# Two routers of a transformer tower: normalised rows scaled on ScalarE, gate product by chunk, a search in small comparisons, and first gathers issued one stage later

## The chip, the cores and the metric

The kernel runs on one core of one Trainium2 chip, as one launch. The metric is the device time of that launch in microseconds, the median over repeated runs. The engines are TensorE (PE, with its weight loads as PEld), VectorE (DVE), ScalarE (ACT), GpSimd (POOL) and SyncE (SP), which run their own instruction streams and meet over semaphores; a queue's waits and drains are listed as PEq, DVEq, POOLq and so on.

## The reference

A token tower with two layers over 2 x 1024 tokens of 256 channels. The change concerns the routers of the two mixture-of-experts steps (layer 0: softmax over `x @ gate_w + gate_b`, top 2 kept with their probabilities; layer 1: as below). Everything else (embedding, softmax attention, the shared and routed experts, the Chebyshev attention) is computed as before.

```python
h = _L0_tok_ref(x, weight, scales)
h = h + _L0_attn_ref(_layernorm(h), ...)
h = h + _L0_ffn_ref(_layernorm(h), ...)
h = h + _L1_attn_ref(_layernorm(h), ...)
h = h + _L1_ffn_ref(_layernorm(h), ...)

def _L1_ffn_ref(x, gate_w, gate_up_w, down_w):
    probs = softmax(x @ gate_w.T)                     # 8 experts
    topw, sel = top_k(probs, 2)
    topw = topw / sum(topw)
    combine = sum(one_hot(sel, 8) * topw[..., None], axis=1)
    gu = einsum('th,efh->etf', x, gate_up_w)
    gate, up = gu[..., :1024], gu[..., 1024:]
    hact = up * gelu(gate, approximate=False)
    return einsum('eth,te->th', einsum('etf,ehf->eth', hact, down_w), combine)
```

## The kernel before, in words

Tokens lie on the 128 partitions, 16 tiles of 128 tokens (NT); a chunk is 4 tiles (512 tokens). The program is a row of blocks (`nc.Block`), one for each stage: attention with the embedding, router of layer 0, experts of layer 0, Chebyshev attention, router of layer 1, experts of layer 1. In a block each engine has its own list of instructions, written out by hand, and at the end of a block every engine drains and all of them meet; nothing of the next block starts before that. There is no planner: the order in each engine's list is the order of the work, and semaphores join the lists.

**A router's head** (`stage_router`, L724; layer 0 and 1 alike). TensorE multiplies by the output projection (`project_and_add`, L705) into all eight PSUM banks, two tiles a bank. VectorE's `norm_rows` (L122) goes chunk by chunk, one chunk ahead: add the projection to h (`add_projection`, L715, one instruction for each tile at L719), mean and variance (L132 to L137), then, once ScalarE has the square root (`norm_root`, L162), a Newton step for the reciprocal root (L143 to L148) and the normalised rows, `xw = (h - mean) * rstd`, one instruction for each tile (L150). TensorE transposes each tile (`transpose_rows`, L168) and ScalarE copies the transposed chunk from PSUM into xT (`keep_turned`, L180). When all four chunks are in xT, TensorE makes the gate product (L1056): 32 columns of weights, chunk c in column group c, k outside and c inside, so that four column groups follow each other. ScalarE copies the logits by expert (L849), TensorE turns them back (L1061), and VectorE goes on from L881 or L883 to the softmax and the two best experts (L884 to L928). TensorE counts how many tokens each expert has (L1080 to L1086); VectorE works out each token's slot (L947 to L966).

**Layer 0 behind that**: TensorE has the shared expert's up-projection (L1071) queued in front of the count, and VectorE's product with ScalarE's gate (L898) stands in front of the slots. POOL first adds a bias to h (L815), as soon as all rows are normalised, and after the slots are known scatters 32 tiles of rows to DRAM (L820). Its own table of the tiles' experts (`number_tiles`, L991 to L997 with `pack`, L977) follows the slots on VectorE.

**Layer 1 behind that** is a search: from the slots find, for every slot of the 39 sorted tiles, which token stands there. VectorE marks each assignment's tile (`at_tile`, L1009) and row (`at_row`, all 32 x 128 comparisons in one instruction, L1011) and numbers the tiles; POOL makes the two marks out of `at_tile` (L829, L833: the token's number within its tile of 128, and the tile's number); TensorE sums them by 32 products (L1093); VectorE reads the result (L1016 to L1022) into `row_ids`. SyncE waits for the tile table, then issues the gate/up weights of tiles 0 and 1 and one more expert's down weights (L799 to L804). POOL waits for `row_ids` and gathers the rows of tiles 0 to 3 (L840, helper L1118) by indirect DMA, and the block ends.

**Experts of layer 1** (`stage_experts`, L1140). For each of 39 tiles TensorE turns the gathered rows (L1415, waits for the gather of that tile), multiplies by gate and up (L1434, waits for that tile's weights), VectorE multiplies the halves (L1375), and TensorE multiplies by the down weights (L1460) one tile behind. Weights of tile j go to slot j mod 2, loaded by SyncE when tile j-2 is through (L1236 to L1239); POOL gathers tile j+4 and adds finished tiles to the output (L1276).

## Time and profile before

| what | value |
|---|---|
| runs | 1390.39 us median of 3 (1389.9 to 1390.62) |
| profiled execution | 1388.36 us, its span 1386.5 us |
| TensorE busy | 1218.5 us (88%) |
| VectorE busy | 706.9 us (51%) |
| ScalarE busy | 490.6 us (35%) |
| POOL busy | 251.3 us (18%) |
| TensorE's mean granted clock | 0.932 of full speed |
| first router | from 484.8 us to 583.9 us |
| second router | from 873.7 us to 946.6 us |

The profile is one execution; times in it are microseconds from the span's start. Busy shares are means over stages with different limits, so the stage is read, not the share: where the two routers stand, TensorE waits.

### The profile page before, as it was taken

The page shows a single profiled execution, that of the slowest core. Times are in us where ns is not written, and L with a number is a line of the kernel's source. Part 1 is how long each engine was busy: PE and PEld are TensorE (multiplying, and loading weights), DVE is VectorE, ACT ScalarE, POOL GpSimd, SP SyncE. Part 2 cuts the span into 40 slices and gives each one's busy share as a digit, 9 for nine tenths or more (in the row PEclk, how much of TensorE's full clock was granted, in tenths as well). Part 3 has the DMA queues.
Part 4 walks back from the last instruction along what each step waited for, and adds up shares of the span by engine and source line. Part 5 has one row for each costly group of instructions (what it writes and reads, how often), then busy time and mean ns, then how long its engine had stood idle before and what let it go on. Part 6 is the DMA issues. An engine that isn't in the chain of part 4 may idle for free. (4 is left out here: it accounts for less than half of the span.)

```text
span 1386.5 us, 22059 instructions
## 1 busy us (share of the span) xinstructions
PE 1218.5 (88%) x7532; PEld 741.8 (53%) x7533; DVE 706.9 (51%) x1310; ACT 490.6 (35%) x958; POOL 251.3 (18%) x254
## 2 busy tenths in 40 slices
PE   4989999999999979599954969726999999999996
PEld 2512333323333264355532423516999999999995
DVE  6797888878887065166638587660111111111111
ACT  1516777767777732033321634101111111111110
POOL 5020000000000005522324000030222222222221
PEclk9959999999999979799986989857999999999998
DMA  4644331330300041222233000525766666666661
GB/s 121 188 155 102 68 63 27 47 69 29 41 23 22 21 164 49 97 70 80 85 109 149 0 1 2 217 96 229 234 215 209 212 227 233 211 209 213 228 228 18
DMA packets 58062, 165.15 MB, mean 119 GB/s; under 512 B 8545, under 2 KB 38433, under 8 KB 51715
## 3 DMA queue, kind: packets, MB, share of 16 engines
q1 hardware_dynamic: 46326, 142.89, 31.7%
q0 software_dynamic: 11664, 21.32, 6.8%
q8 instruction: 43, 0.70, 0.2%
q14 instruction: 29, 0.24, 0.1%
HBM read 133.90 MB, written 31.20 MB: 119 GB/s over the span
## 5 line engine op out<-in xcount | busy, mean ns | idle before, releaser
L552 DVE TENSOR_REDUCE NM<-banks 128x1 f32<-128x1024 f32 x256 | 300.4, 1217 | 63.1 <-PE banks L598 62.3
L532 ACT ACTIVATE arena<-banks 128x512 f32<-128x512 f32 x512 | 266.4, 604 | 101.9 <-PE banks L629 99.6
L1434 PE MATMUL banks<-arena 128*128 128x128 f32 x2496 | 287.2, 276 | 1.2 <-DVE arena L1375 1.2
L1434 PEld LDWEIGHTS banks<-arena 128*128 128x128 f32 x2496 | 284.0, 193 | 1.4 <-ACT arena L1327 1.4
L1460 PE MATMUL banks<-arena 128*128 x780 | 182.5, 381 | 2.1 <-DVE arena L1395 1.1
L1375 DVE TENSOR_TENSOR arena<-arena,banks 128x1024 f32<-128x1024 f32 x39 | 47.6, 1221 | 264.8 <-PE banks L1434 264.8
L598 PE MATMUL banks<-arena 96*128 96x512 bf16 x512 | 170.9, 407 | 4.1 <-ACT arena L331 1.1
L629 PE MATMUL banks<-arena 99*128 99x512 bf16 x512 | 154.0, 387 | 4.0 <-issue 2.7
L1460 PEld LDWEIGHTS banks<-arena 128*128 128x128 f32 x780 | 142.1, 190 | 20.7 <-issue 4.0
L638 PE MATMUL banks<-arena 128*32 128x512 f32 x1024 | 146.4, 612 | 0.0
L1327 ACT ACTIVATE arena<-banks 128x256 f32<-128x256 f32 x78 | 29.4, 377 | 291.9 <-PE banks L1415 291.9
L629 PEld LDWEIGHTS banks<-arena 99*128 99x128 bf16 x512 | 40.3, 98 | 132.1 <-DVE NM L552 75.0
L598 PEld LDWEIGHTS banks<-arena 96*128 96x128 bf16 x512 | 48.4, 99 | 110.9 <-ACT arena L532 45.9
L1320 ACT ACTIVATE arena<-banks 128x512 f32<-128x512 f32 x78 | 42.3, 594 | 130.2 <-PE banks L1434 130.2
L1118 POOL DMA_INDIRECT arena<-rows,next_ids x35 | 34.4, 984 | 294.6 <-DVE next_ids L1354 294.6
L174 PE MATMUL banks<-const,xw 128*128 128x128 f32 x128 | 24.9, 354 | 64.1 <-DVE xw L150 64.1
L1425 PE MATMUL banks<-arena 128*128 x156 | 76.6, 615 | 0.0
L1395 DVE TENSOR_SCALAR arena<-banks,arena 128x256 f32<-128x256 f32 x39 | 18.9, 484 | 104.0 <-PE banks L1460 104.0
L1276 POOL DMA_INDIRECT out_rows<-arena x39 | 61.8, 1585 | 48.8 <-DVE arena L1395 38.4
L1415 PE MATMUL banks<-const,arena 128*128 128x128 f32 x156 | 31.5, 285 | 31.9 <-PEq L766 29.8
L174 PEld LDWEIGHTS banks<-const,xw 128*128 128x128 f32 x128 | 19.2, 178 | 69.2 <-DVE xw L150 49.1
L1259 POOL DMA_INDIRECT parts<-arena x39 | 37.8, 970 | 100.1 <-DVE arena L1395 100.1
(187 smaller groups left out, 1136.4 us busy)
## 6 DMA issues: line engine op xcount, KB each, us to landing
arena<-in_gu SPq DMA_DIRECT2D x39, 2048.0 KB, 7.7
arena<-qk_parts SPq DMA_DIRECT2D x96, 128.0 KB, 5.0
arena<-in_dn SPq DMA_DIRECT2D x8, 1024.0 KB, 11.7
qk_parts<-arena SPq DMA_DIRECT2D x16, 384.0 KB, 3.1
arena<-rows SPq DMA_DIRECT2D x39, 136.0 KB, 2.1
rows<-const SPq DMA_DIRECT2D x7, 680.0 KB, 3.4
arena<-in_w SPq DMA_DIRECT2D x1, 4608.0 KB, 17.8
arena<-parts SPq DMA_DIRECT2D x8, 512.0 KB, 8.0
```

What stands on the lines that cost most here:

```text
L174: ins = nc.tensor.transpose(mem.ps[:, bank(c) + k, (i % 4) * P:(i % 4 + 1) * P], source(i, k), mem.ident)
L532: nc.scalar.activation(mem.e[:, u % 4, j * N:(j + 1) * N], mem.ps[:, pair_of(unit_mod(s, qb, u)).start + j, :], ACT.Exp).then_inc(exp_done, 1)
L552: nc.vector.tensor_reduce(mem.NM[:, qb, mb:mb + 1], mem.ps[:, pair, :], AX.XY, ALU.max, negate=True).then_inc(ms_free, 1)
L598: ins = nc.tensor.matmul(mem.ps[:, pair.start + kh, :], QO[0:KROWS, s, hh, q0:q0 + P], KO[0:KROWS, s, hh, kh * N:(kh + 1) * N], start=True ...
L629: nc.tensor.matmul(mem.ps[:, bank + j, :], KO[0:KMAX, s, hh, kc * P:(kc + 1) * P], QO[0:KMAX, s, hh, qb * N:(qb + 1) * N], start=True, sto ...
L638: ins = nc.tensor.matmul(mem.ps[32 * hh:32 * hh + 32, 6 + qb, :], mem.vst[:, s, kc, hh, :], mem.e[:, u % 4, j * N:(j + 1) * N], start=(kc ...
L1276: nc.gpsimd.indirect_dma_start(out=acc, out_offset=bass.IndirectOffsetOnAxis(ap=meta[:, (s - LAG) % 4, NE:NE + 1].bitcast(U32), axis=0), i ...
L1320: ins = nc.scalar.activation(g[:, p, q * N:(q + 1) * N], mem.ps[:, GU[0] + q, :], ACT.Gelu)
L1375: nc.vector.tensor_tensor(hT[:, p, :, :].rearrange("p c t -> p (c t)"), g[:, p, :], mem.ps[:, GU[1]:GU[1] + 2, :].rearrange("p a b -> p (a ...
L1425: ins = nc.tensor.matmul(mem.ps[:, GU[p], :], xgT[:, p, k, :], w[:, k, :], start=(k == 0), stop=(k == KD - 1))
L1434: ins = nc.tensor.matmul(at, mem.gu[:, p, k, f * P:(f + 1) * P], xgT[:, p, k, :], start=(k == 0), stop=(k == KD - 1))
L1460: ins = nc.tensor.matmul(mem.ps[:, Y, 0:D], hT[:, p, c, :], w2[:, c, :], start=(c == 0), stop=(c == FT - 1))
```

## The change

Four things are rewritten in the routers; the last also touches the experts of layer 1.

1. In chunks 0 to 2 VectorE no longer writes the normalised rows. It makes `shift = -mean * rstd` (one 128x4 instruction), and ScalarE writes `xw = rstd * h + shift` tile by tile. The last chunk stays on VectorE. ScalarE copies its transposed half k=0, VectorE the half k=1. The projection is added for two tiles at a time.
2. TensorE makes the gate product of a chunk as soon as its xT is there, behind the next chunk's transposes, in halves of 256 tokens; the logits by expert are copied in halves by ScalarE and VectorE. One of the two sums of masks goes.
3. Layer 1's search: ScalarE makes the token marks, VectorE the tile marks (behind the numbering of the tiles), and `at_row` is 32 comparisons with a bf16 row of numbers (made once, at the start); TensorE starts each of its 32 products when its own comparison is done. POOL has no part in it.
4. POOL issues the gathers of tiles 0 to 3 at the start of the experts' block. SyncE loads only tile 0's gate/up weights in the router; tile 1's wait in the experts' block until the fourth gather has landed. All six down weights that were left are loaded at the router's start.

Semaphores that both routers use are now one each (counting on), which changes their values only. The diff, cut:

```diff
 norm_rows:
+        if scale_ready is not None and c < NT // 4 - 1:
+            nc.vector.scalar_tensor_tensor(mem.shift[:, g], mem.mv[:, g, 0], -1.0, mem.rstd[:, g],
+                                           ALU.mult, ALU.mult).then_inc(scale_ready, 1)
+            return
         for i in range(4 * c, 4 * c + 4):
             nc.vector.tensor_scalar(mem.xw[:, i, 0:D], mem.h[:, i, :], mem.mv[:, i, 0:1], mem.rstd[:, i:i + 1],
...
+def scale_rows(nc, act, mem, use, c, scale_ready, xn_ready):
+    act.wait_ge(scale_ready, (use // 2) * (NT // 4 - 1) + c + 1)
+    for i in range(4 * c, 4 * c + 4):
+        nc.scalar.activation(mem.xw[:, i, 0:D], mem.h[:, i, :], ACT.Identity, bias=mem.shift[:, i:i + 1],
+                             scale=mem.rstd[:, i:i + 1]).then_inc(xn_ready, 1)
...
-def root_and_keep(nc, act, mem, use, turned, xT_ready):
+def root_scale_keep(nc, act, mem, use, scale_ready, xn_ready, turned, xT_ready):
+    last = NT // 4 - 1
     norm_root(nc, act, mem, use, 0)
+    norm_root(nc, act, mem, use, 1)
+    scale_rows(nc, act, mem, use, 0, scale_ready, xn_ready)
     for c in range(NT // 4):
-        if c + 1 < NT // 4:
-            norm_root(nc, act, mem, use, c + 1)
-        keep_turned(nc, act, mem, c, turned, xT_ready)
+        if c + 2 <= last:
+            norm_root(nc, act, mem, use, c + 2)
+        if c + 1 < last:
+            scale_rows(nc, act, mem, use, c + 1, scale_ready, xn_ready)
+        keep_turned(nc, act, mem, c, turned, xT_ready, ks=range(KD) if c < last else (0,))
...
 stage_router, sync:
-                for e in range(NE - DN_EARLY - 1):
+                for e in range(NE - DN_EARLY):
                     load_down(sp, mem, io, e)
...
-                for j in range(2):
-                    load_gate_up(sp, mem, io, tile_expert(nc, sp, word, j + 1), j)
-                for e in range(NE - DN_EARLY - 1, NE - DN_EARLY):
-                    load_down(sp, mem, io, e)
+                load_gate_up(sp, mem, io, tile_expert(nc, sp, word, 1), 0)
                 sp.wait_ge(rows_out, 16)
...
 gpsimd:
-                pool.wait_ge(tile_known, 1)
-                nc.gpsimd.tensor_tensor(marks[:, :, 0, :], at_tile, ...)
-                for k in range(TOP_K):
-                    nc.gpsimd.tensor_tensor(marks[:, k * NT:(k + 1) * NT, 1, :], ...)
-                pool.wait_ge(rows_out, 16)
-                pool.wait_ge(ids_ready, 1)
-                for j in range(4):
-                    gather_rows(nc, mem, mem.row_ids[:, j:j + 1], j)
...
 scalar:
-            act.wait_ge(by_expert, 1)
-            nc.scalar.activation(lgT, mem.ps[:, 3, :], ACT.Copy).then_inc(by_expert_kept, 1)
+            act.wait_ge(by_expert, 2 * layer + 1)
+            nc.scalar.activation(lgT[:, 0:N // 2], mem.ps[:, 0, 0:N // 2], ACT.Copy).then_inc(by_expert_kept, 1)
...
+            else:
+                act.wait_ge(tile_known, 1)
+                nc.scalar.activation(marks[:, :, 0, :], at_tile, ACT.Copy,
+                                     scale=mem.const[:, K_TOK:K_TOK + 1]).then_inc(marked, 1)
...
 vector:
+            dve.wait_ge(turned, 2 * last + KD)
+            nc.vector.tensor_copy(mem.xT[:, KD - 1, last * N:(last + 1) * N],
+                                  mem.ps[:, 2 * last + KD - 1, :]).then_inc(last_kept, 1)
...
+            dve.wait_ge(by_expert, 2 * layer + 2)
+            nc.vector.tensor_copy(lgT[:, N // 2:N], mem.ps[:, 1, 0:N // 2]).then_inc(by_expert_kept, 1)
...
-            link(nc.vector.tensor_tensor(mem.mask_bf[:, :], mem.mask[:, 0, :], mem.mask[:, 1, :], ALU.add))
-            nc.vector.tensor_tensor(mem.mask[:, 2, :], mem.mask[:, 0, :], mem.mask[:, 1, :], ALU.add).then_inc(mask_ready, 1)
+            nc.vector.tensor_tensor(mem.mask_bf[:, :], mem.mask[:, 0, :], mem.mask[:, 1, :], ALU.add).then_inc(mask_ready, 1)
...
-                nc.vector.tensor_tensor(at_row, const[:, None, K_J:K_J + P].broadcast_to([P, NS, P]),
-                                        row_f[:, :, None].broadcast_to([P, NS, P]), ALU.is_equal).then_inc(row_known, 1)
                 number_tiles()
                 nc.vector.memset(mem.r2[:, :], 0.0).then_inc(tab_ready, 1)
+                dve.wait_ge(tile_known, 1)
+                nc.vector.tensor_tensor(marks[:, :, 1, :].rearrange("p (k i) j -> p k i j", k=TOP_K), ...,
+                                        ALU.mult).then_inc(marked, 1)
+                for n in range(NS):
+                    nc.vector.tensor_scalar(at_row[:, n, :], mem.j_bf, row_f[:, n:n + 1], None,
+                                            ALU.is_equal).then_inc(row_known, 1)
                 dve.wait_ge(found_ready, 1)
...
 tensor:
+            def rate(c):
+                pe.wait_ge(xT_ready, 2 * c + 2 if c < last else 2 * c + 1)
+                if c == last:
+                    pe.wait_ge(last_kept, layer + 1)
+                for b in range(2):
+                    t0 = c * N + b * (N // 2)
+                    for k in range(KD):
+                        ins = nc.tensor.matmul(mem.ps[32 * c:32 * c + 32, b, 0:N // 2], gate[:, k, :],
+                                               mem.xT[:, k, t0:t0 + N // 2], start=(k == 0), stop=(k == KD - 1))
+                    if c == last:
+                        ins.then_inc(by_expert, 1)
+            turn(0)
+            for c in range(NT // 4):
+                if c + 1 < NT // 4:
+                    turn(c + 1)
+                rate(c)
...
-                pe.wait_ge(row_known, 1)
-                pe.wait_ge(marked, 1 + TOP_K)
+                pe.wait_ge(marked, 2)
                 for n in range(NS):
+                    pe.wait_ge(row_known, n + 1)
...
 stage_experts, sync:
-                    if not fixed(j) or 2 <= j < n_tiles:
-                        sp.wait_ge(gu_ps, PRODUCTS_1 * j - PRODUCTS_1)
+                    if not fixed(j) or 1 <= j < n_tiles:
+                        if fixed(j) and j == 1:
+                            sp.wait_ge(loaded[3], 16)
+                        else:
+                            sp.wait_ge(gu_ps, PRODUCTS_1 * j - PRODUCTS_1)
                         load_gate_up(sp, mem, io, of(0), s % 2)
...
 gpsimd:
             if layer == 1:
+                for j in range(4):
+                    gather_rows(nc, mem, mem.row_ids[:, j:j + 1], j)
                 pool.wait_ge(mem.acc_in, 16 * (T // N + 1))
```

## Rows read from the trace of the kernel before

**Rows 1.** The chain that ended last, in order of time: start us, us, what.
```profile
...
946.62 0.68 PE banks L1415 x2
...
959.01 7.38 PE banks L1434 x64
...
```

**Rows 2.** The second router's block (L766): POOL's drains, ns min/median/max, first and last start.
```profile
...
L766 POOLq DRAIN  x2: 2667/7161/11655, 580.8 to 934.7; - x2
...
```

**Rows 3.** Timeline, end of the second router: start us, us, engine, line, operation.
```profile
...
932.48 0.20 DVE L1022 SCALAR_TENSOR_TENSOR row_ids<-arena 128x39 int32<-128x39 f32 x1
...
933.50 1.04 POOL L1118 DMA_INDIRECT arena<-rows,row_ids  x1 [4.24 <-DVE row_ids L1022]
...
937.36 0.95 POOL L1118 DMA_INDIRECT arena<-rows,row_ids  x1 [0.30 <-issue]
...
```

**Rows 4.** DMA issues from 925 to 950 us: the first gathers, median us to landing.
```profile
...
arena<-rows,row_ids POOLq DMA_INDIRECT x4, 8.5
```

**Rows 5.** Gathers (L1118), then gate/up loads (L1136), whole run: issue to landing.
```profile
...
DMA to landing us min/median/max: 2.8/3.0/8.8
...
DMA to landing us min/median/max: 7.4/7.7/13.7
```

**Rows 6.** Timeline, the second router's search.
```profile
...
920.10 4.42 DVE L1011 TENSOR_TENSOR arena<-const,arena 128x4096 bf16<-128x4096 f32 x1
...
931.68 0.24 DVE L1016 COPY arena<-banks 128x78 f32<-128x78 f32 x1 [1.20 <-PE banks L1093]
...
```

**Rows 7.** Busy time by stretch: PE, PEld, DVE, ACT, POOL; then TensorE's clock.
```profile
...
485.00:488.00 3.00, 3.00 (x16) 3.00 (x16) 0.00 (x0) 1.08 (x2) 0.00 (x0) 0.50 0.38 63
488.50:490.00 1.50, 1.50 (x16) 1.41 (x13) 0.00 (x0) 1.50 (x4) 0.00 (x0) 1.00 1.06 360
851.20:860.00 8.80, 8.80 (x168) 3.23 (x176) 7.82 (x7) 0.77 (x1) 0.00 (x0) 1.00 0.02 4
901.30:904.60 3.30, 3.30 (x16) 0.57 (x16) 0.00 (x0) 0.00 (x0) 0.00 (x0) 0.50 0.00 0
...
```

**Rows 8.** Timeline, the second router's head; xN counts the instructions merged.
```profile
...
887.63 1.04 PE L174 MATMUL banks<-const,xw 128*128 128x128 f32 x8
...
890.05 1.38 DVE L150 TENSOR_SCALAR xw<-h,mv,rstd 128x256 f32<-128x256 f32 x4
...
897.84 1.09 ACT L184 ACTIVATE xT<-banks 128x512 f32<-128x512 f32 x2 [2.93 <-PE banks L174]
...
898.35 1.97 PE L174 MATMUL banks<-const,xw 128*128 128x128 f32 x8 [0.33 <-DVE xw L150]
...
901.27 0.20 PEld L1056 LDWEIGHTS banks<-xT,gate 128*32 128x32 f32 x8 [1.36 <-ACT xT L184]
901.28 3.60 PE L1056 MATMUL banks<-xT,gate 128*32 128x512 f32 x16 [0.96 <-ACT xT L184]
...
906.37 0.29 DVE L883 COPY lg<-banks 128x128 f32<-128x128 f32 x1 [6.98 <-PE banks L1061]
...
```

**Rows 9.** Groups of instructions, shapes apart, by engine (ScalarE, then VectorE): busy us, mean ns.
```profile
...
L1316 ACT ACTIVATE arena<-arena 128x256 f32<-128x256 f32 x39 | 16.2, 416 | 28.4 <-DVE arena L1367 28.4
...
L859 ACT ACTIVATE arena<-banks,b_shared 128x512 f32<-128x512 f32 x8 | 5.1, 684 | 26.3 <-PE banks L1071 26.3
...
L859 ACT ACT_TABLE_LOAD x1 | 1.3, 1283 | 4.4 <-PE banks L1071 4.4
...
L1395 DVE TENSOR_SCALAR arena<-arena 128x256 f32<-128x256 f32 x39 | 13.8, 353 | 6.1 <-DVE arena L1390 5.8
...
```

**Rows 10.** Timeline, the first router.
```profile
...
517.01 8.84 POOL L815 TENSOR_TENSOR h<-h,arena 128x4096 f32<-128x4096 f32 x1 [67.74 <-DVE xw L150]
...
532.96 1.41 DVE L898 SCALAR_TENSOR_TENSOR arena<-banks,b_shared,arena 128x512 f32<-128x512 f32 x2 [0.69 <-ACT arena L859]
...
537.58 0.09 DVE L992 MEMSET tf<- 128x42 f32 x1
...
540.01 0.17 DVE L987 CAST tab<-words 128x10 int32<-128x10 f32 x1
...
```

More of the change, by code:

```diff
@@ L117, in step_counter, with norm_rows @@
     return link
-def norm_rows(nc, dve, link, mem, use, prepare, follow, xn_ready, ahead=1):
+def norm_rows(nc, dve, link, mem, use, prepare, follow, xn_ready, ahead=1, scale_ready=None, xn_last=None):
     stats_done, means_done, var_ready, sd_ready = mem.norm_sems
@@ L712, in project_and_add, with add_projection @@
         ins.then_inc(done, 1)
-def add_projection(nc, dve, mem, projected, h_ready, c):
-    for i in range(4 * c, 4 * c + 4):
-        dve.wait_ge(projected, 2 * (i // 2) + 2)
-        nc.vector.tensor_tensor(mem.h[:, i, :], mem.ps[:, i // 2, (i % 2) * D:(i % 2 + 1) * D],
-                                mem.h[:, i, :], ALU.add).then_inc(h_ready, 1)
-    dve.wait_ge(h_ready, 4 * c + 4)
+def add_projection(nc, dve, mem, projected, h_ready, c, layer):
+    for n in (2 * c, 2 * c + 1):
+        dve.wait_ge(projected, NT * layer + 2 * n + 2)
+        rows = mem.h[:, 2 * n:2 * n + 2, :]
+        nc.vector.tensor_tensor(rows, mem.ps[:, n, :].rearrange("p (i c) -> p i c", i=2), rows,
+                                ALU.add).then_inc(h_ready, 1)
+    dve.wait_ge(h_ready, NT // 2 * layer + 2 * c + 2)
 def stage_router(nc, mem, io, sem, layer):
@@ L746, in stage_router @@
     assert a.at <= (mem.w1_at if layer == 0 else mem.gu_at)
-    acc, gate, gate_in = mem.acc[layer], mem.gate, sem(t + "gate_in")
-    projected, h_ready = sem(t + "projected"), sem(t + "h")
+    acc, gate = mem.acc[layer], mem.gate
     step, xn_ready, turned, xT_ready = (sem(t + n) for n in ("step", "xn", "turned", "xT"))
-    by_expert, by_expert_kept = sem(t + "by_expert"), sem(t + "by_expert_kept")
+    scale_ready, xn_last, last_kept, by_expert, by_expert_kept = mem.router_sems
+    gate_in, projected, h_ready, logits, shifted, exped, mask_ready, counted, slots_ready = mem.router_once
     use = 1 + 2 * layer
-    logits, shifted, exped, mask_ready, counted, slots_ready = (
-        sem(t + n) for n in ("logits", "shifted", "exped", "mask", "counted", "slots"))
     if layer == 0:
@@ L938, in _ @@
                     shared_act(0, f)
-            dve.wait_ge(counted, 1)
+            dve.wait_ge(counted, layer + 1)
             j128 = const[:, K_J128:K_J128 + NT]
@@ L1894, in build_tower @@
         mem.acc_in = sem("acc_in")
+        mem.router_once = tuple(sem("c_" + n) for n in (
+            "gate_in", "projected", "h", "logits", "shifted", "exped", "mask", "counted", "slots"))
+        mem.router_sems = tuple(sem("c_" + n) for n in ("scale", "xn_last", "last_kept", "by_expert", "by_expert_kept"))
         mem.chunk_in = [sem(f"chunk_in{c}") for c in range(T // N)]
```

78 lines of the change are left out of this document (39 added, 39 removed).

## The prediction

> **What bounds the kernel now.** I read first the chain of waits that ended last, in order of time. It reaches back only to 946.62 us, the second expert stage's first TensorE instruction, and from there TensorE runs without gaps to the end [rows 1]. So whatever moves 946.62 moves the end one for one, and whatever makes tile 1's first product (959.01) wait would cost as much. The question is what stands before 946.62 and before the same point of layer 0.
>
> Backwards from there: all engines leave the router block together, and the last to leave is POOL, whose drain lasts 11.66 us and ends at 946.4 [rows 2]. The row numbers were ready at 932.68; POOL issued the first four gathers from 933.50 to 938.3 [rows 3], and these landed 8.5 us after issue [rows 4], while a gather's median is 3.0 [rows 5]. So 13.94 us lie between the last answer of the search and the first TensorE instruction. In front of it is the search: VectorE's comparison of all 128 rows holds 920.10 to 924.52, and behind it and POOL's marks the found numbers are read at 931.68 [rows 6]. In front of that is the router's head, VectorE's chain of four chunks, then the gate product and the logits at 906.37 [rows 8]. Layer 0 has the same head; behind it TensorE's shared up-projection and ScalarE's gate set when VectorE goes on (532.96, behind ScalarE) [rows 10], then 32 scatters by POOL.
>
> **The change part by part**, in the times of layer 1.
>
> *Head, VectorE.* In chunks 0 to 2 the four scalings (1.38 together [rows 8]) go to ScalarE and leave one 128x4 product, some 0.1. Chunk 1's scaling stood at 890.05, so with chunk 0's 1.3 gone its shift is ready at 888.85. The additions by pairs save under 0.2 a chunk more, which I don't count.
>
> *Head, ScalarE.* One scaling out of SBUF with two per-partition operands is not in the trace. ScalarE's SBUF activation of 256 elements takes 0.416, its 512 with a per-partition bias 0.684 [rows 9]; between these I take 0.6 for the last and 0.5 for each before it, 2.1 a chunk. Chunk 1 is scaled from 888.9 to 891.0, chunk 0's two evictions (1.09 [rows 8]) end at 892.1; root 3 and chunk 2's scaling (shift at 893.1) end at 895.2, chunk 1's evictions at 896.3. Root 3 is done before VectorE asks for it, so nothing queued behind the new waits is late.
>
> *Head, TensorE.* Before, four column groups took their products side by side: four passes of 512 columns, 3.60 in all [rows 8], at 0.50 of the clock [rows 7]. Now each chunk stands alone in its group: 8 pieces of 256 columns in series, 3.45 a chunk at the low level (1.2 GHz), 1.75 at 2.4. Four chunks are 13.8 or 7, where 3.6 stood. Only the last was exposed before; now TensorE is the path from 892.1. The transposes of a chunk cost 1.04 at the upper level and 1.97 at most at the lower one [rows 8]. If the clock falls as it did before, chunk 0's product (to 895.6) and chunk 2's transposes (to 897.3) are slow and the rest fast: product 1 to 899.05, transposes 3 to 900.1, products 2 and 3 to 903.6. If it stays up, ScalarE's evictions pace it: product 1 from 896.4, transposes 3 to 899.2, products to 902.65. From its end to the logits took 906.37 less 904.88, 1.5; the copy by halves on two engines makes it 1.3. Logits at 904.9 or 903.95, a gain of 1.45 or 2.4: I take 1.9, since the engine is a little busier than in the trace, where it fell. That a quarter of the array holds the clock is in the trace: with 32x32 pieces alone it was 1.00 from 851.2 to 860 [rows 7].
>
> *Layer 0* gets these 1.9 whole, and no more: one mask sum fewer and POOL's addition out of the way (it runs from 517.01 for 8.84 [rows 10]) are hidden by the shared up-projection, which sets 532.96. VectorE's new PSUM copy of the last half chunk meets that addition. If it waited for it (to 522.0), it would cost some 3; I take nothing, as the copy has no second SBUF input.
>
> *Layer 1's mask:* one 128x128 operation less, 0.3 (as L883's shape [rows 8]).
>
> *Search.* Removed: 11.58 from 920.10 to 931.68 [rows 6]. In its place: numbering of the tiles undisturbed, 2.7 (537.58 to 540.18 in layer 0, with one memset [rows 10]); POOL's mark product on VectorE, 1248 elements at the 1.08 ns of L1011's 4096, with a start 1.45; 32 comparisons of 128 elements; TensorE's last product 0.3, its others follow one by one. ScalarE's marks run beside the numbering and are covered. A small comparison is not in the trace: below, L1011 itself is 4.4 for as many elements; above, L150's 1.38 for four is 0.345 each, 11.0. The nearest is L1395 out of SBUF with one per-partition operand, 0.353 for 256 [rows 9]; with 128 fewer at 1.08 ns it is 0.215, and 32 are 6.9. Sum 11.35, gain 0.2. The Trainium skill (VectorE: DVE Perf Modes, "The perf-mode tier table" and "The TRN2 errata") gives this operation, bf16 in SBUF, four elements a cycle, 58 + 32 cycles: an estimate of 3.0 for the 32, and by it the whole would come to 1372.7. The same formula gives L1395 0.194 where the trace has 0.353, so I go by the row.
>
> *Gathers.* The block now ends behind VectorE. Its last result reached 932.68; I take 0.3 for the meeting of the engines (an estimate: from the drain's end at 946.4 to 946.62 it was 0.2), and the 0.82 from there to POOL's first issue that it needed before [rows 3]. At the median of 3.0 [rows 5] TensorE starts 4.1 behind the row numbers, not 13.94. Tile 1's gather is issued 1.3 later, which delays its transposes by 0.25. Gain 9.5. What is late next: tile 1's weights now wait for the fourth gather. Counted from the first issue: fourth issue 3.86 later [rows 3], landed 6.9, SyncE's issue 7.3, weights landed at the median of 7.7 [rows 5] 15.0. TensorE wants them 3.0 plus 959.01 less 946.62 plus 0.25 behind, at 15.6. Just covered; the maximum of 13.7 would cost 5.4. Tile 0's weights are asked for before the small comparisons and land before TensorE's start. The sixth down weight moves ahead of the stores on SyncE's queue, 1 MB more long before anyone reads it: nothing.
>
> *Start of the program:* one more 128x128 conversion while VectorE waits for the embedding: nothing.
>
> **Sum:** 1.9 + 1.9 + 0.3 + 0.2 + 9.5 = 13.8. The profiled execution took 1388.36 (span 1386.5), so 1374.6 by its own time; the median shown is 1390.39, 2.0 above it, and carries over to **1376.6**.
>
> **Rivals.**
> *The first loads stay slow.* The gathers take 8.5 as before, or tile 1's weights 13.7: 5.5 of the 9.5 are lost, **1382.1**. For it: gathers beside weight loads took 8.5 [rows 4]. Against: one 2 MB load is then in flight, not two and a down weight, and it ends about as the gathers begin. Chance 0.12.
> *Costly small comparisons:* 32 at L150's 0.345, 11.0 in place of 6.9, **1380.7**. Chance 0.08.
> *The low clock through all gate products.* A run of 3.45 at the low level, broken by transposes, four times: 13.8 + 2 x 1.75 from 892.1 and a slow tail put the logits at 911.2, a loss of 4.8 a router where I count 1.9 of gain: 13.4 back, **1390.0**, no change. Against it: transposes alone (485 to 488 at 0.50, 488.5 to 490 at 1.00) raised the clock [rows 7]. The Trainium skill (TensorE: Matmul & The Clock Gate, "Part 4: PE-mode transpose") has it that transposes don't count as work for the clock, which is this rival; by that rule the sum is 0.4, by the rows 13.8, and the rows disagree with the rule. Chance 0.06.
> *ScalarE's new function needs a table of its own:* five loads of 1.28 (as L859's table load [rows 9]) a router, 12.8, **1389.4**, the change's gain all but gone. It is not in the trace; copies beside the square root need none. Chance 0.02.
> *Slower: the products in series don't hide their weight loads.* Place: TensorE between 892 and the logits. In one column group a piece's weights may have to wait until the piece before is through: 0.20 [rows 8] for each of 32 pieces a router, 6.4, on top of the low clock. For two routers 12.8, on 1390.0, is **1402.8**. It decides from about 0.05 a piece on. For it: the products now have no other group to run beside. Against: before, the loads stood inside a pass of 0.86 without lengthening it. Chance 0.04.
>
> **How the numbers follow.** The forecast has 0.68, its own range 1372 to 1380 (head 1.45 to 2.4 a router, comparisons 4.4 to 8). The range that should hold 8 in 10 reaches to the first two rivals and, below, to cheap comparisons and a held clock: **1371 to 1385**. A measurement of this kernel can tell about 0.2%, 2.8 us. Faster: 0.68 + 0.12 + 0.08 = 0.88. Same: 0.06 + 0.02 = 0.08. Slower: 0.04.
>
> **What would show it.** POOL's drain in the second router ends at once; its first gather starts about 1.1 behind the last search result and lands in 3; TensorE starts some 4 behind it. VectorE's 32 comparisons take 0.2 each and TensorE's products follow them; numbering takes 2.7 with no POOL beside it. Twelve scalings stand on ScalarE in each router, 0.5 apart; the gate product's last chunk ends near 903 less layer 0's gain; the clock is at 1.00 by the second chunk. A late start with POOL idle, a gap before tile 1's first product, or 0.50 through all four products would make me wrong.

## The result, and the profile after

| | before | after |
|---|---|---|
| median of the first series of runs, us | 1390.14 (1386.21 to 1390.62, 4 runs) | 1365.8 (1365.37 to 1372.53, 4 runs) |
| ratio after to before, 95% interval | | 0.9848 (0.9823 to 0.9874) |
| profiled execution, us (span) | 1388.36 (1386.5) | 1366.1 (1364.3) |
| TensorE's mean granted clock | 0.932 | 0.951 |

The forecast was 1376.6 with a range of 1371.0 to 1385.0. The direction was right, the size was not: the time lies 5 us under the range. In two later series of runs, each beside its own runs of before, the changed kernel ran at 1367.89 (6 runs, ratio 0.9867, 0.9847 to 0.9887) and at 1368.01 (4 runs, 0.986, 0.9836 to 0.9884).

**The second expert stage's start.** The timeline of the changed kernel from the last answer of the search on, for [rows 1, 3]:

```profile
...
919.61 0.24 DVE L1032 COPY arena<-banks 128x78 f32<-128x78 f32 x1 [0.34 <-PE banks L1128]
...
920.40 0.20 DVE L1038 SCALAR_TENSOR_TENSOR row_ids<-arena 128x39 int32<-128x39 f32 x1
921.59 1.05 POOL L1153 DMA_INDIRECT arena<-rows,row_ids  x1 [184.20 <-POOLq L784]
...
924.48 0.69 PE L1455 MATMUL banks<-const,arena 128*128 128x128 f32 x2 [4.90 <-DMA arena<-rows,row_ids]
925.46 0.95 POOL L1153 DMA_INDIRECT arena<-rows,row_ids  x1 [0.30 <-issue]
...
926.31 8.72 PE L1474 MATMUL banks<-arena 128*128 128x128 f32 x64
...
936.43 7.38 PE L1474 MATMUL banks<-arena 128*128 128x128 f32 x64 [1.19 <-DVE arena L1415]
...
```

TensorE now starts 3.88 us behind the row numbers (920.60 to 924.48) where it stood 13.94, and it waits for one gather, not for the end of a block. Tile 1's product (936.43, was 959.01) waits for VectorE, not for weights. The next two views are the DMA issues from 905 to 945 us, for [rows 4], and POOL's drains at the block's end, for [rows 2]; of its two drains the second router's is the short one, 47 ns, now that no gather stands in front of it:

```profile
...
arena<-rows,row_ids POOLq DMA_INDIRECT x4, 2.8
```

```profile
...
L784 POOLq DRAIN  x2: 47/1357/2667, 574.5 to 867.2; - x2
...
```

**The search**, timeline, for [rows 6]: the numbering ends first, the weights of tile 0 are asked for at 913.83 (the line merges this request with tile 1's, at 928.43), then come the 32 comparisons with TensorE's products beside them.

```profile
...
908.55 1.46 DVE L1019 TENSOR_TENSOR arena<-const,arena 128x1248 f32<-128x1248 f32 x1
...
912.63 1.44 DVE L1024 TENSOR_TENSOR arena<-arena,const 128x1248 bf16<-128x1248 f32 x1
...
913.83 14.96 SPq L1171 DMA_DIRECT2D arena<-in_gu  x2
...
913.98 5.29 DVE L1029 TENSOR_SCALAR arena<-j_bf,arena 128x128 bf16<-128x128 bf16 x32
...
914.38 5.20 PE L1128 MATMUL banks<-arena 128*128 128x78 bf16 x32 [9.91 <-DVE arena L1029]
...
```

**The head of the second router**, timeline of TensorE, then ScalarE's scaling of one chunk, for [rows 8]:

```profile
...
885.34 1.91 PE L1083 MATMUL banks<-xT,gate 128*32 128x256 f32 x8 [0.52 <-ACT xT L196]
887.18 1.82 PE L186 MATMUL banks<-const,xw 128*128 128x128 f32 x8
889.53 1.91 PE L1083 MATMUL banks<-xT,gate 128*32 128x256 f32 x8 [0.52 <-ACT xT L196]
891.38 1.09 PE L186 MATMUL banks<-const,xw 128*128 128x128 f32 x8
892.40 2.83 PE L1083 MATMUL banks<-xT,gate 128*32 128x256 f32 x16
...
```

```profile
...
886.44 2.08 ACT L176 ACTIVATE xw<-h,shift,rstd 128x256 f32<-128x256 f32 x4 [0.87 <-DVE shift L150]
...
```

Three things are about as forecast: four scalings take 2.08 (2.1 forecast), no table is loaded for them, and a chunk's product at the upper clock takes 1.91 (1.75 forecast). One is not: the last two chunks' products together take 2.83 and not two times 1.75.

**Where the 22.2 us between the two profiles are.** Both timelines cut at the same events; the rows for the kernels of the experiments come from their timelines in the same way. "Head" is from the projection's first product to VectorE's first read of the logits; "search" from the tile comparison (L1009 before, L1019 after) to the read of the found numbers; "start" from VectorE's last row-number operation to TensorE's first product behind it.

| kernel | router 1's projection starts at | head 1 | from there to router 2's projection | head 2 | search | start |
|---|---|---|---|---|---|---|
| before | 491.32 | 32.70 | 349.72 | 32.63 | 12.96 | 14.14 |
| after | 487.88 | 29.70 | 349.57 | 29.37 | 11.06 | 4.08 |
| only_conversion | 493.03 | 32.68 | 348.66 | 33.13 | 12.95 | 13.82 |
| only_start | 486.96 | 32.68 | 349.93 | 32.66 | 12.96 | 7.91 |
| only_head | 490.27 | 29.62 | 349.89 | 29.35 | 12.97 | 14.19 |
| only_search | 489.46 | 32.70 | 349.67 | 32.66 | 11.06 | 11.61 |
| after_again | 490.41 | 29.39 | 349.83 | 29.37 | 11.06 | 4.05 |
| after_beside | 489.62 | 29.38 | 349.50 | 29.36 | 11.06 | 4.07 |
| product_at_end | 485.39 | 27.95 | 349.84 | 29.62 | 11.06 | 4.04 |
| products_apart | 492.56 | 30.70 | 350.79 | 30.48 | 11.06 | 4.08 |
| numbering_late | 490.98 | 29.39 | 349.49 | 29.35 | 10.77 | 9.17 |
| gathers_in_block | 489.94 | 29.55 | 349.86 | 29.36 | 11.06 | 8.19 |
| one_early_three_late | 487.87 | 27.72 | 351.61 | 27.06 | 11.06 | 4.05 |
| one_early_beside | 493.95 | 27.08 | 350.42 | 27.06 | 11.05 | 4.06 |

From before to after: 3.00 + 3.26 in the heads, 1.90 in the search, 10.06 at the start, and 0.32 for the mask (from the logits to the tile comparison 12.35, then 12.03) are 18.5. The other 3.4 lie ahead of the first router, where the change has only one conversion. The first column has no order by kernel (485 to 494). The changed kernel itself was profiled three times (after, after_again, after_beside): its first router starts at 487.88, 490.41 and 489.62, and the times of these executions, 1366.1, 1368.45 and 1367.57, differ in the same order and by nearly as much.

### The profile page after: what moved, and what is told of

Same layout as the page of the kernel before. It is cut to its first block and busy times, and to the rows that moved or that the text cites. A ratio compares the mean times of both kernels' runs of the same rounds, so it can differ in the third digit from the quotient of the medians.

```text
span 1364.3 us, 22146 instructions
## 1 busy us (share of the span) xinstructions
PE 1218.4 (89%) x7564; PEld 741.7 (54%) x7565; DVE 699.1 (51%) x1311; ACT 502.4 (37%) x981; POOL 242.6 (18%) x251
## 5 line engine op out<-in xcount | busy, mean ns | idle before, releaser
L186 PE MATMUL banks<-const,xw 128*128 128x128 f32 x128 | 22.0, 309 | 54.0 <-DVE xw L154 51.9
L1801 PE MATMUL banks<-arena 32*32 32x512 f32 x704 | 40.6, 612 | 12.6 <-DVE arena L1710 10.8
## 6 DMA issues: line engine op xcount, KB each, us to landing
arena<-in_w SPq DMA_DIRECT2D x1, 4608.0 KB, 18.5
```

## The experiments

### Each part alone, on the kernel before

**only_start**: the gathers, tile 1's weights and the sixth down weight as in the change, nothing else.

```diff
-                pool.wait_ge(ids_ready, 1)
-                for j in range(4):
-                    gather_rows(nc, mem, mem.row_ids[:, j:j + 1], j)
...
             if layer == 1:
+                for j in range(4):
+                    gather_rows(nc, mem, mem.row_ids[:, j:j + 1], j)
                 pool.wait_ge(mem.acc_in, 16 * (T // N + 1))
```

> Kernel before with the first gathers moved into the experts' block, tile 1's weights behind the fourth gather and the sixth down weight moved ahead; nothing else. Theory (the terms as the trace after shows them): 10.06 us from the row numbers to TensorE's first product instead of 13.94 less 0.0, so some 1380.1, and nothing changes before 932 us. Rival (the moved gathers only pay when the search is short and POOL holds no marks): under 6 us, above 1384. A second rival: the 3.4 us that are gone before the first router belong to every changed program, then 1376.7.

1378.57 us (4 runs) against 1386.86 (1379.18 to 1391.15, 19 runs): 0.9935 (0.9916 to 0.9955). That is 8.3 us less, with an interval that reaches down to 6.2. By the trace the start takes 7.91, a gain of 6.2 and not of 10 (the 10.06 in the expectation is the gain, not the wait). The DMA view from 905 to 945 us and the timeline say why:

```profile
...
927.45 20.13 SPq L1129 DMA_DIRECT2D arena<-in_gu  x3
...
928.33 0.20 DVE L1015 SCALAR_TENSOR_TENSOR row_ids<-arena 128x39 int32<-128x39 f32 x1
929.51 1.04 POOL L1111 DMA_INDIRECT arena<-rows,row_ids  x1 [4.39 <-POOLq L766]
...
936.24 0.69 PE L1413 MATMUL banks<-const,arena 128*128 128x128 f32 x2 [8.74 <-DMA arena<-rows,row_ids]
...
```

```profile
...
arena<-rows,row_ids POOLq DMA_INDIRECT x4, 5.1
```

Tile 0's weights are asked for 2 us ahead of the first gather, and the gathers land 5.1 us after issue and not 2.8. In the changed kernel the search has put 7.8 us between the two (913.83 to 921.59). So the parts are not independent.

**only_head**: the changed kernel with search and start as before.

```diff
-            root_and_keep(nc, act, mem, use, turned, xT_ready)
+            root_scale_keep(nc, act, mem, use, scale_ready, xn_ready, turned, xT_ready)
...
+            for c in range(NT // 4):
+                if c + 1 < NT // 4:
+                    turn(c + 1)
+                rate(c)
```

> Kernel before with the routers' head alone (ScalarE scales three chunks, gate product by chunk, one mask sum fewer); search and first gathers as before. Theory (two traces compared: 3.0 in router 1, 3.3 in router 2, 0.3 for the mask): 6.6 us, 1383.5. Rival (the prediction's terms, 1.9 a router and 0.3, the rest of the trace's gain being the clock's chance position): 4.1 us, 1386.0. If what is gone before the first router hangs on these edits as well, 10 us, 1380.1.

1379.7 (4 runs), 0.9938 (0.9915 to 0.9961). The heads take 29.62 and 29.35: the theory's 3.0 and 3.3 to a tenth, and they are there whatever stands behind them.

**only_search**: the comparisons, the marks and the order of the numbering.

```diff
-                nc.vector.tensor_tensor(at_row, const[:, None, K_J:K_J + P].broadcast_to([P, NS, P]),
-                                        row_f[:, :, None].broadcast_to([P, NS, P]), ALU.is_equal).then_inc(row_known, 1)
                 number_tiles()
...
+                for n in range(NS):
+                    nc.vector.tensor_scalar(at_row[:, n, :], mem.j_bf, row_f[:, n:n + 1], None,
+                                            ALU.is_equal).then_inc(row_known, 1)
```

> Kernel before with the search alone (32 small comparisons, marks on VectorE and ScalarE, the conversion at the start). Theory: 1.9 us less until the found numbers are read, and POOL, free of marks, issues its gathers as soon as they are there: 1388.2. Rival (prediction): 0.2 us, 1389.9. The block's drain of 11.66 us stays, as the gathers are still in the router's block.

1382.22 (10 runs), 0.9967 (0.9945 to 0.999). The search is 1.9 shorter, as the theory had it, but the start is shorter too, 11.61 and not 14.14: again the weights are asked for earlier (922.11, where the gathers start at 929.73), and the gathers land after 6.4 instead of 8.5 us. Both theories had overlooked that.

**only_conversion**: the conversion at the start and its tile.

```diff
+        nc.vector.tensor_copy(mem.j_bf, mem.const[:, K_J:K_J + P])
```

> Kernel before with the one extra conversion of 128x128 to bf16 at the start and its tile, nothing else. Theory (the 3.4 us before the first router are the position of the clock's rise in time, not an edit): 1390.1 within 2 us, the first product of the embedding 6.5 or 5.2 us by chance. Rival (the conversion or the moved tiles shift the start so that the clock rises earlier every time): 1386.7, the first product 5.2 us in the profile.

1385.27 (10 runs), 0.9988 (0.9967 to 1.001): no difference that can be measured. The first embedding product takes 6.57 us before, 5.85 here, 5.21 in the first profile of the changed kernel and 6.17 in its second. So the 3.4 us ahead of the first router belong to the execution that was profiled and not to the change.

### The start, taken apart

**gathers_in_block**: the changed kernel with the four gathers at the end of the router's block.

```diff
+            else:
+                pool.wait_ge(rows_out, 16)
+                pool.wait_ge(ids_ready, 1)
+                for j in range(4):
+                    gather_rows(nc, mem, mem.row_ids[:, j:j + 1], j)
```

> The changed kernel with the four first gathers back in the router's block, whose end waits for them; one weight load in flight as in the changed kernel. Theory (the block's end waits for the fourth gather where TensorE needs only the first, and that costs the 3.9 between their issues): first product 1.05 and 3.9 and 2.9 and some 0.3, 8.2 us behind the row numbers instead of 4.08, 1372. Rival (the end of the block cost nothing of its own, and the 14 us were slow gathers alone): under 5, 1368.5. Second rival (the drain adds a time of its own, as the 11.66 us before suggest): over 11, 1375.

1370.0 (4 runs), 2 us above the changed kernel's later medians, between the theory's time and the first rival's. In the trace the start takes 8.19, the theory's number; the gathers land after 2.8 here as well. The drain lasts 5.675 us:

```profile
...
L784 POOLq DRAIN  x2: 2667/4171/5675, 576.4 to 924.8; - x2
...
```

So the block's end has little price of its own: the drain ends at 930.5, 0.3 ahead of TensorE's first product, about when the fourth gather (issued at 927.50) has landed, and waiting for that one instead of the first is the 4.1 us.

**numbering_late**: the numbering of the tiles behind the comparisons, and the request for weights with it.

```diff
-                number_tiles()
-                nc.vector.memset(mem.r2[:, :], 0.0).then_inc(tab_ready, 1)
                 dve.wait_ge(tile_known, 1)
...
                                             ALU.is_equal).then_inc(row_known, 1)
+                number_tiles()
+                nc.vector.memset(mem.r2[:, :], 0.0).then_inc(tab_ready, 1)
```

> The changed kernel with the numbering of the tiles behind the small comparisons, so that tile 0's weights are asked for some 6.7 us later, just ahead of the first gathers; VectorE has the same work. Theory (the gathers are slow when they go beside a weight load, and the new place of the numbering is what frees them): TensorE's first product 7.5 to 8 us behind the row numbers instead of 4.08, as with the start alone (7.91), 3.7 us more in all, 1371.5; the first weights themselves may then be late by up to 1 us more. Rival (the gathers don't mind the load): 4.1, and 1368.

1371.72 (4 runs), 3.8 above after_again. The start takes 9.17: more than the theory's 8, by 0.8 us that POOL needs longer to its first issue.

```profile
...
922.76 0.20 DVE L1038 SCALAR_TENSOR_TENSOR row_ids<-arena 128x39 int32<-128x39 f32 x1
923.19 29.39 SPq L1171 DMA_DIRECT2D arena<-in_gu  x4
924.78 1.05 POOL L1153 DMA_INDIRECT arena<-rows,row_ids  x1 [183.45 <-POOLq L784]
...
931.93 0.69 PE L1455 MATMUL banks<-const,arena 128*128 128x128 f32 x2 [12.24 <-DMA arena<-rows,row_ids]
...
```

The request goes out at 923.19, 1.6 us ahead of the first gather, and the first tile's rows take 7.15 us from issue to use (924.78 to 931.93) instead of 2.89. The order of VectorE's work alone, with the same instructions, is worth 5.1 us at the start of this trace, against 0.3 that the late numbering gains in the search. Why a load beside them slows the gathers, which go over another DMA queue, no run shows.

### The head, taken apart

**product_at_end**: the gate product of all chunks at the end, four column groups side by side; ScalarE still scales.

```diff
+            for c in range(NT // 4):
+                turn(c)
...
+            for b in range(2):
+                for k in range(KD):
+                    for c in range(NT // 4):
+                        t0 = c * N + b * (N // 2)
+                        ins = nc.tensor.matmul(mem.ps[32 * c:32 * c + 32, b, 0:N // 2], gate[:, k, :],
```

> The changed kernel with the gate product of all chunks at the end, the four column groups side by side, as before; ScalarE still scales three chunks. Theory (the gate products between the transposes keep TensorE's clock up): without them the product at the end falls to 0.50 again and takes 3.6 instead of the 2.8 that the last two chunks take now, and starts 0.8 later, so 1.6 us a router, 1369. Rival (the gain of the head is ScalarE's scalings alone and the clock stays up): product 1.8, logits within 0.3 us of those of the changed kernel, 1366.

1365.54 (4 runs), 0.9853 (0.9831 to 0.9875): the rival's time, but neither was right in both routers. Timeline of TensorE, first and second router, then the same stretches with the clock behind the five engines' busy times:

```profile
...
505.36 3.87 PE L186 MATMUL banks<-const,xw 128*128 128x128 f32 x16 [2.27 <-ACT xw L176]
510.10 1.93 PE L1084 MATMUL banks<-xT,gate 128*32 128x256 f32 x32 [0.88 <-DVE xT L875]
...
883.11 3.87 PE L186 MATMUL banks<-const,xw 128*128 128x128 f32 x16 [2.27 <-ACT xw L176]
887.86 3.64 PE L1084 MATMUL banks<-xT,gate 128*32 128x256 f32 x32 [0.88 <-DVE xT L875]
...
```

```profile
...
505.40:507.30 1.90, 1.79 (x8) 1.08 (x9) 1.53 (x5) 1.90 (x5) 0.09 (x1) 0.77 0.00 0
507.30:509.20 1.90, 1.90 (x10) 1.52 (x8) 0.00 (x0) 1.56 (x4) 1.90 (x1) 0.50 0.00 0
510.10:512.00 1.90, 1.90 (x32) 1.10 (x32) 0.00 (x0) 0.75 (x2) 1.90 (x1) 1.00 0.00 0
...
885.00:887.00 2.00, 1.98 (x10) 1.58 (x8) 0.00 (x0) 1.65 (x5) 0.00 (x0) 0.50 0.99 351
887.90:891.50 3.60, 3.60 (x32) 1.50 (x32) 0.00 (x0) 1.63 (x2) 0.00 (x0) 0.50 0.03 11
...
```

The sequence of work is the same in both routers: transposes, a gap of 2.27, transposes, a gap of 0.88, 32 pieces. In the first the clock is back at 2.4 GHz for the product, and the head is 1.75 shorter than after's; in the second it stays at 1.2 and the head is 0.25 longer. The second router is the fair comparison with before: its product stands at the same place, at the same clock and takes as long (3.64, was 3.60), and still the head is 3.01 shorter. So nearly the whole gain comes from the rest of the rewritten head: with three chunks' scalings on ScalarE, VectorE's last scaling in the changed kernel ends 21.55 us behind the projection's start, and 25.52 before. The pairs of additions have 0.3 of it (single_additions); the copies split between two engines were not tried alone. The product by chunk adds 0.25 where it goes with a clock that stays up, and costs more than it gives where the clock is up without it; each case was seen in one profile.

**products_apart**: the last chunk's product held until the one before it is through.

```diff
                 if c == last:
                     pe.wait_ge(last_kept, layer + 1)
+                    pe.wait_ge(apart, layer + 1)
...
+                if c == last - 1:
+                    ins.then_inc(apart, 1)
```

> The changed kernel with the last chunk's gate product held until the one before it is through (one semaphore more). Theory (products of neighbouring chunks run in different column groups and overlap; 16 pieces took 2.83 us where one chunk's 8 take 1.75 to 1.91): the last product ends 0.7 to 1.0 us later in each router, logits 30.2 us behind the projection's start instead of 29.37 in the second. Rival (the 2.83 is a pace of 0.177 a piece that any 16 pieces have): no more than the semaphore's 0.1 us.

One run, 1374.23, whose first router starts late (492.56). Heads of 30.70 and 30.48 (after_again: 29.39 and 29.37), 1.1 to 1.3 more: the products of two neighbouring chunks do run into one another, and the forecast had them in series.

**single_additions**: the residual additions by one row tile.

```diff
+        for i in range(2):
+            row = mem.h[:, 2 * n + i, :]
+            ins = nc.vector.tensor_tensor(row, mem.ps[:, n, i * D:(i + 1) * D], row, ALU.add)
+        ins.then_inc(h_ready, 1)
```

> The changed kernel with the residual additions by single row tiles of 256 instead of pairs of 512. Theory (what the prediction left out of the head, under 0.2 a chunk, is small): logits 29.4 to 29.8 us behind the projection's start in both routers. Rival (the additions carry a good part of the head's 3 us): 30.2 or more.

One run, 1367.81. Heads of 29.69 and 29.68, so beside after_again's the pairs are worth 0.3 a router.

### The small comparisons

**fp32_comparisons** reads the constants as they are, **four_comparisons** cuts the old comparison in four.

```diff
-                    nc.vector.tensor_scalar(at_row[:, n, :], mem.j_bf, row_f[:, n:n + 1], None,
+                    nc.vector.tensor_scalar(at_row[:, n, :], const[:, K_J:K_J + P], row_f[:, n:n + 1], None,
```

> The changed kernel with the 32 small comparisons reading the row numbers as fp32 (the constants themselves) instead of bf16; the output stays bf16. Theory (the term was mis-sized because the nearest row of before was an fp32 operation; bf16 from SBUF is what makes 0.165 us a piece): 0.20 to 0.22 a piece as the prediction had it, 6.4 to 7.0 for the 32 instead of 5.29, found numbers read 12.2 to 12.8 us behind the start. Rival (the type makes no difference; the price is a fixed cost a piece): 5.3 again, 11.06.

```diff
+                for n in range(0, NS, 8):
+                    nc.vector.tensor_tensor(at_row[:, n:n + 8, :], const[:, None, K_J:K_J + P].broadcast_to([P, 8, P]),
+                                            row_f[:, n:n + 8, None].broadcast_to([P, 8, P]),
+                                            ALU.is_equal).then_inc(row_known, 8)
```

> The changed kernel with the 32 comparisons of 128 in four of 1024 elements, each as the old comparison of 4096 (fp32 in), TensorE's products behind each. Theory (VectorE's time per element sets it: 1.08 ns each, 4 times 1.1 us and 0.6 for the last eight products): the found numbers read 10.8 us behind the start instead of 11.06, 0.2 to 0.6 us less, 1365.5. Rival (fp32 in and a broadcast cost more when cut): 4 times 1.3 us, 0.5 us more.

Groups by line, shapes apart, of the first (busy time, then the mean of one), and the timeline of the second:

```profile
...
L1029 DVE TENSOR_SCALAR arena<-const,arena 128x128 bf16<-128x128 f32 x32 | 6.4, 277 | 0.0
...
```

```profile
...
916.16 4.62 DVE L1029 TENSOR_TENSOR arena<-const,arena 128x1024 bf16<-128x1024 f32 x4
...
```

With fp32 in (one run, 1366.42), a comparison takes 6.4 / 32 = 0.20 and the search 12.14 us; with bf16 in, 5.29 / 32 = 0.165 and 11.06. The type is the difference, as the theory had it. (The mean of one, 277 ns, is longer than the pace, since neighbours overlap.) The four pieces save 0.7 on VectorE and give back 0.5 at the last eight products: 10.84, the theory's lower end. Their time, 1368.25 (5 runs), can't be told from the changed kernel's.

### More runs, and a version with one product early

**after_again** is the changed kernel with more runs. **one_early_three_late** does chunk 0's product between the transposes and chunks 1 to 3 side by side at the end; **one_early_four_comparisons** adds the four pieces.

```diff
+            turn(0)
+            turn(1)
+            pe.wait_ge(xT_ready, 2)
+            rate((0,))
+            turn(2)
+            turn(3)
...
+            rate((1, 2, 3))
```

> The changed kernel itself, with more runs. Theory (the parts are nearly additive and the three runs of before that the prediction started from lay high in a wide spread: 1390.4 against a median of 1386.9 in 19 runs): 1366 to 1368 median and a difference of 19.5 us to before. Rival (the 3.4 us before the first router belong to the change): 1366 and a difference of 24 to a before of 1390.

> The changed kernel with the gate product of chunk 0 between the transposes of chunks 1 and 2, and those of chunks 1 to 3 at the end, side by side in three column groups. Theory (ScalarE's scalings are the head's gain; the product by chunk lies on the path with 2.83 for the last two and holds chunk 3's transposes back; a product side by side takes 1.9 where the clock is up, and chunk 0's product in the idle gap keeps it up): logits some 27.2 us behind the projection's start in both routers instead of 29.4, 4.4 us in all, about 1363.5. Rival (the clock falls before the last product all the same): 3.6 for it, 28.9, 1 us in all, about 1367.

> The same with the comparisons in four pieces of 1024 elements. Theory: 0.2 us less until the found numbers are read (10.84 instead of 11.06), so the same time within what can be measured, about 1363.3. Rival: the effects disturb one another, above 1366.

> The changed kernel, beside the next one on one chip. Theory and rival: 1366 to 1368.

> The kernel with chunk 0's gate product early and chunks 1 to 3 side by side at the end, beside the changed one on one chip. Theory (the traces: logits 1.9 us earlier in router 1 and 2.3 in router 2): 4 us below the changed kernel. Rival (the two are the same, and the difference between the two calls was the spread of the runs): within 1.5 us of it.

| kernel | median, us | ratio to before, 95% interval |
|---|---|---|
| after_again | 1367.89 (1366.25 to 1373.03, 6 runs) | 0.9867 (0.9847 to 0.9887) |
| one_early_three_late | 1364.47 (1361.9 to 1369.63, 5 runs) | 0.9837 (0.9812 to 0.9862) |
| one_early_four_comparisons | 1365.26 (1362.43 to 1367.57, 5 runs) | 0.983 (0.9809 to 0.9851) |
| after_beside | 1368.01 (1367.29 to 1369.94, 4 runs) | 0.986 (0.9836 to 0.9884) |
| one_early_beside | 1364.21 (1363.04 to 1368.01, 5 runs) | 0.9829 (0.9809 to 0.9849) |

The last two ran on one chip, against one set of runs of before (1388.93, 9 runs): 3.8 us between the medians, near the theory's 4, but the intervals of the ratios overlap: by the times alone the order of the two is likely and not shown. Timeline of TensorE in the second router of one_early_three_late:

```profile
...
885.38 1.91 PE L1080 MATMUL banks<-xT,gate 128*32 128x256 f32 x8 [0.52 <-ACT xT L196]
887.23 2.70 PE L186 MATMUL banks<-const,xw 128*128 128x128 f32 x16
891.02 1.93 PE L1080 MATMUL banks<-xT,gate 128*32 128x256 f32 x24 [1.10 <-ACT xT L196]
...
```

Three chunks side by side take 1.93, as long as one alone, and the early product fills the gap in which the clock fell. Head 2 is 2.3 shorter than after's and head 1 2.0. In this profile the 2.0 are gone by the second router (351.61 against 349.57), but the first router keeps them: behind the projection's start, TensorE's first product of layer 0's expert stage stands at 87.76, was 89.73. They go in that stage, where TensorE's granted clock was lower in this execution: 0.77 in its first 12 us (0.85 in after), and the last four pieces of the down-projection took 2.07 us (1.13 in after). The two kernels profiled beside each other show it otherwise: of one_early_beside's lead over after_beside 1.4 us are left at the second router, and the second head adds 2.3. That is 3.7 by the traces, and 3.8 by the medians.

## Why the prediction was wrong

**Right.** The bound and its mechanism: the start of the second expert stage hung on the end of a block that waited for gathers. Predicted 4.1 us behind the row numbers, measured 3.88. Tile 1's weights are just covered: asked for at 928.43, landed after 7.5, wanted at 936.43. The weights of tile 0, asked for at 913.83, land after 7.7, as the first gather goes out (921.59). The forecast's "against" to its first rival, that the load ends about as the gathers begin, is what numbering_late shows: with the request late, 5.1 of the 10.06 are lost. That it did so with no margin left is luck. ScalarE's pace in the head (chunk 1 scaled 17.3 behind the projection by the forecast, 17.2 in product_at_end), no table load, the mask's 0.3 and the numbering's 2.6 (2.7 predicted) stand as written.

**Wrong** are three terms of the sum, and its base, which comes last here and is the largest.

*The head: 1.9 a router predicted, 3.00 and 3.26 measured.* Two steps failed. The products of the last two chunks were put in series, 3.5; they take 2.83, and products_apart shows that it is their running into one another. And the clock: in the second router it stayed up from the first chunk on, the case priced at 2.4 (2.4, 0.65 for the two products and 0.2 for an earlier start of all products make the 3.26; the earlier start is that of the paired additions, put at nothing, which single_additions has at 0.3). In the first router chunk 0's product was slow (3.53) as the low case had it, but the transposes behind it took 1.09, not the 1.7 that were set; in the two later profiles of the same kernel it took 1.91 there too, so this differs from one execution to the next. The forecast took the middle of its two cases, and no router had that. The product by chunk, which the forecast made TensorE's path, is not where the gain comes from: product_at_end has nearly the same without it.

*The small comparisons: 6.9 predicted, 5.29 measured,* which made the search's gain 1.9 and not 0.2. The nearest row was an fp32 operation [rows 9], and with fp32 in it would have been right to 0.5 (6.4). The Trainium skill (VectorE: DVE Perf Modes, "The perf-mode tier table" and "The TRN2 errata") gave 3.0 by its formula, as an estimate. By the same formula bf16 instead of fp32 saves 0.033 us a piece (an estimate too), and 0.035 is what the two kernels show; the fixed part is too low, and the section on the errata itself says that the formula comes out too low for a single operation.

*The start: 9.5 predicted, 10.06 measured.* The forecast took off 0.25 for tile 1's later gather; its transposes come 0.13 later (1.35 behind tile 0's, was 1.22), which this cut does not contain. The rest is 0.1 for the meeting of the engines and the issue together (0.99 for 1.12), 0.1 for the landing (2.89 for 3.0), and rounding.

*The base: 1390.39.* As measured, these terms and the mask add up to 18.5 where 13.8 were forecast. Taken from the forecast's base they give 1371.9, which its range holds; the 1365.8 lies 6.1 lower. The step that failed is "the median shown is 2.0 above it, and carries over": three runs that agreed within 0.8 us were taken for the kernel's time, and the range was hung on them. The 48 runs of before in the four later series lie between 1379.18 and 1391.85, with medians of 1386.86 to 1388.93, so the base was 1.5 to 3.5 too high. The changed kernel has a spread too: 1367.9 and 1368.0 in the later series, 2.1 to 2.2 above the first. Beside their own runs of before these are 19.1 and 20.9 less, so that 0.6 to 2.4 us stay without a term. What the spread goes with is on record: of the 48 runs, the five with a mean granted clock of 0.931 took 1389.85 to 1391.85, the seven with 0.936 1384.52 to 1386.31. Why one execution is granted more than another no run shows.

*The rivals.* None came. The low clock through all products asked for the clock to fall and stay; it stayed low through one product of four, and through the one of product_at_end in its second router. The Trainium skill has a rule (TensorE: Matmul & The Clock Gate, "Part 4: PE-mode transpose") by which transposes don't count for the clock. In product_at_end the clock came back from 0.50 to 1.00 with nothing but transposes ahead of it in the first router, and did not in the second with the same transposes. The rule alone does not tell the two apart.

## What to carry to other kernels

A transfer that is late may be slow because of what its own program asks for just ahead of it: look at which large load runs beside the small ones, on whatever queue, and put it some microseconds earlier or behind; here the order of two pieces of VectorE's work was worth 5 us at that place with no instruction changed. Take the block's end apart from what it waits for: the drain cost what the fourth gather cost. And before forecasting against a median, ask how far the runs of the same kernel spread: three that agree within 0.1% can lie 0.2% off.

## What was not expected of the hardware

- Matrix products in neighbouring column groups issued one chunk after the other overlap: 16 pieces of 256 columns took 2.83 us, 8 took 1.91; three chunks interleaved (24 pieces) took 1.93, four (32 pieces) as well.
- Four gathers landed 2.8 us after issue with a 2 MB load asked for 7.8 us before, 5.1 with it 2.1 us before, and 8.5 with two such loads and a 1 MB load beside them.
- VectorE's comparison of 128 elements against a per-partition number ran at 0.165 us a piece from bf16 and 0.20 from fp32, both with bf16 out.
- The same sequence of TensorE's work in the two routers of one execution had its last product once at 1.00 and once at 0.50 of the clock (1.93 and 3.64 us).
- VectorE's copy out of PSUM beside POOL's addition in the first router took 0.69 (513.57), the same as without it in the second (892.50). Its subtraction with both inputs in SBUF did not: begun beside that addition it ended 0.15 us behind it, after 0.49 us in after, 1.33 in before, 2.23 in product_at_end, 2.46 and 3.09 in the two profiles with one product early; in products_apart, where it began behind the addition's end, it took 0.29. In the changed kernel this costs nothing: VectorE's product behind it waits 1.92 for ScalarE's gate anyway.
